# Three small jobs of the opening given to other engines, in five newly searched instruction orders

**Profiler page.** The page is one execution under the profiler, slowest core; times in us unless marked ns, Lnnn a source line. Parts: engine busy times, 40 slices in busy tenths (PEclk is TensorE's granted clock), DMA queues, the critical chain, the costliest instruction groups (busy, mean ns, idle before and its releaser), DMA issues.

```text
span 195.4 us, 4306 instructions; the slowest of 8 cores (194.8 to 195.4 us)
## 1 busy us (share of the span) xinstructions
PE 181.8 (93%) x1524; PEld 145.3 (74%) x1524; DVE 162.2 (83%) x341; ACT 103.5 (53%) x198; POOL 99.7 (51%) x142
## 2 busy tenths in 40 slices
...
GB/s 146 265 19 158 165 67 207 197 76 140 78 1 0 77 1 3 243 79 0 5 2 0 54 3 184 139 4 1 81 133 116 6 1 95 70 5 0 54 0 54
DMA packets 11860, 14.30 MB, mean 73 GB/s; under 512 B 1280, under 2 KB 10688, under 8 KB 11840
## 3 DMA queue, kind: packets, MB, share of 16 engines
...
## 4 chain that ended last, share of the span: by engine, by line
PE 64%; DVE 27%; issue 5%; ACT 1%; POOL 1%; DVEq 0%; ACTq 0%
PE ps L757 7%; DVE negm L1270 6%; PE ps L946 6%; PE ps L793 6%; PE ps L991 5%; PE ps L975 4%; PE ps L899 4%; PE ps L874 4%; PE ps L808 3%; PE ps L826 3%; PE ps L834 3%; DVE work L558 3%; PE ps L870 3%; PE ps L829 3%; DVE q_neg L547 2%
## 5 line engine op out<-in xcount | busy, mean ns | idle before, releaser
L1270 DVE TENSOR_REDUCE negm<-ps 128x4 f32<-128x768 f32 (+4 forms) x40 | 38.9, 1001 | 1.7 <-PE ps L839 0.9
L1082 ACT ACTIVATE work<-ps 128x1024 f32<-128x1024 f32 (+3 forms) x40 | 32.0, 827 | 10.4 <-PE ps L874 7.3
L681 POOL TENSOR_TENSOR ln_rs<-ln_ve,neg_half 128x1 f32<-128x1 f32 x16 | 10.3, 644 | 46.7 <-DVE ln_ve L1176 46.6
L757 PE MATMUL ps<-identb 128*128 128x512 bf16 x94 | 26.1, 407 | 2.2 <-POOLq L636 2.2
L568 POOL TENSOR_TENSOR work<-work,q_scale 128x768 f32<-128x768 f32 (+4 forms) x18 | 17.7, 986 | 18.1 <-DVE work L559 17.5
L1014 ACT ACTIVATE work<-ps 128x256 f32<-128x256 f32 (+3 forms) x38 | 16.3, 435 | 9.9 <-PE ps L899 6.3
L554 POOL TENSOR_TENSOR work<-work,q_inv 128x768 f32<-128x768 f32 (+4 forms) x18 | 17.5, 970 | 0.0
L757 PEld LDWEIGHTS ps<-identb 128*128 128x128 bf16 x94 | 9.1, 103 | 11.2 <-issue 2.2
L899 PE MATMUL ps<-work 128*32 128x256 f32 (+3 forms) x352 | 17.4, 321 | 0.0
L826 PE MATMUL ps<-rows 127*128 127x128 f32 (+3 forms) x64 | 15.7, 355 | 1.0 <-DVE negm L1270 0.7
L865 PE MATMUL ps<-rows 128*128 128x256 f32 (+1 forms) x96 | 15.9, 296 | 0.1
...
## 6 DMA issues: line engine op xcount, KB each, us to landing
...
```

The source lines that it names most:

```text
L757: pe.matmul(ps[:, bank, :], identb[:, :], repeated(identb, 4), start=True, stop=True, skip_group_check=True)
L1082: act.activation(dst, head_columns(s, n, heads)[:, :, skip:n], ACT.Exp, scale=HD ** -0.5)\
L1270: dve.tensor_reduce(dst, src, AX_X, ALU.max, negate=True).then_inc(sems["max_done"], 1)
```

**Old kernel.**

| | before |
|---|---|
| time, median of 3 | 197.18 us (197.16 to 197.2) |
| the profiled execution: time / span of the slowest core | 197.48 us / 195.4 us |
| PE busy | 181.8 us (93%) |
| VectorE (DVE) busy | 162.2 us (83%) |
| ScalarE (ACT) busy | 103.5 us (53%) |
| GpSimd (POOL) busy | 99.7 us (51%) |
| the chain that ended last | PE 64%, DVE 27%, issue 5% |

**Task.**

```python
x = x + L0_attn(layernorm(x), gamma, beta, w_qkv)     # 16 heads of 16, causal, no output projection
x = x + L0_ffn(layernorm(x), w_gate, w_up, w_down)    # 704 wide, SiLU; x, h and the weights fp4 by blocks of 16
x = x + L1_attn(layernorm(x), Wq, bq, Wk, bk, Wv, bv, Wo, bo)  # 16 heads of 16, window of 64
x = x + L1_ffn(layernorm(x), w_gate, w_up, w_down)    # 768 wide, SiLU, integer weights / 127
```

**Change tried.** The fill of `v_pad` with ones goes from a VectorE memset to a ScalarE copy, first on its list. The low part of the first of the two chunks of the layer-0 projection weights (`w0.0`) goes from VectorE to GpSimd; that of the second stays on VectorE, and `qk` and `v` wait for both through two semaphores. `unit_before` now names a step of the earlier half for the first two `u` steps of a half. All five orders are replaced. The two fills of the key rows (`kpad.0`) stand first on VectorE's list in both kernels.

```diff
 def unit_before(step):
-    return ("u", step[1], step[2] - 2) if step[0] == "u" else c_before(step, 2)
+    if step[0] == "u":
+        return ("u", step[1], step[2] - 2) if step[2] >= 2 else ("u", step[1] - 1, step[2] + 2)
+    return c_before(step, 2)
...
-        "w0": {"w0_hi": 1, "w0_lo": 1},
+        "w0": {"w0_hi": 1, f"w0_lo{i % 2}": 1},
...
 # GpSimd
+                if kind == "w0":
+                    pool.wait_ge(*at("w0_hi", step))
+                    pool.tensor_tensor(w_qkv0[1][:, i, :], w0_stage[:, i, :], w_qkv0[0][:, i, :].bitcast(F32), ALU.subtract)\
+                        .then_inc(sems["w0_lo0"], 1)
...
 # TensorE, qk and v
-                        pe.wait_ge(*at("w0_lo", ("w0", EC - 1)))
+                        pe.wait_ge(*at("w0_lo0", ("w0", 0)))
+                        pe.wait_ge(*at("w0_lo1", ("w0", 1)))
...
 # ScalarE
+                if kind == "vpad":
+                    copy(v_pad[:, :, :, :], unit[:, 0:1].unsqueeze(1).unsqueeze(1).to_broadcast([P, 2 * T, NH, 2 * HD]))\
+                        .then_inc(sems["v_padded"], 1)
...
 # VectorE
-                elif kind == "vpad":
-                    dve.memset(v_pad[:, :, :, :], 1.0).then_inc(sems["v_padded"], 1)
```

The opening of each list (the rest is permuted likewise):

```diff
 PE
-warm.10@0 tp.0.0@7 warm.1@0 tp.0.1@4 warm.13@0 qk.0.0@3 qk.0.1@0 warm.15@1 v.0@2 max.0.0.0@3 max.0.0.1@0 tp.1.0@5
-tp.1.1@2 warm.4@6 negmax.0.0@3 wt.0.0@6 wt.0.1@5 max.0.1.0@0 max.0.1.1@1 qk.1.0@4 negmax.0.1@6 max.0.2.0@3
+warm.11@0 tp.0.1@2 warm.1@0 tp.0.0@3 warm.11@0 qk.0.0@2 qk.0.1@4 v.0@7 warm.3@0 tp.1.0@0 tp.1.1@6 warm.4@1
+max.0.0.0@2 max.0.0.1@3 warm.2@1 wt.0.0@6 wt.0.1@2 negmax.0.0@4 max.0.1.0@3 max.0.1.1@6 qk.1.0@5 exp.0.0.0@2
 PE, around the first down projections
-exp.1.3.3@4 wt.5.0@1 pv.1.3.0@2 pv.1.3.1 pv.1.3.2 pv.1.3.3 u.1.2@5 out.1.3@0 u.1.3@1 hT.1.0@5 wt.5.1@0 warm.15@3
-dn.1.0@0 hT.1.1@4 warm.12@3 tpF.2.0@7 dn.1.1 warm.1@3 u.2.0@1 hT.1.2@7 u.2.1@4 dn.1.2@6 hT.1.3@1 warm.1@3 tp.2.0@3
+pv.1.3.0@3 pv.1.3.1 pv.1.3.2 pv.1.3.3 tpF.1.1@1 out.1.3@4 wt.5.0@6 wt.5.1@5 warm.1@7 u.1.2@0 u.1.3@6 hT.1.0@1
+warm.7@2 dn.1.0@2 hT.1.1@3 warm.8@4 tpF.2.0@6 warm.3@4 dn.1.1 u.2.0@4 u.2.1@1 hT.1.2@3 warm.5@0 dn.1.2@7 hT.1.3@0
 ACT
-w0.0 w0.1 tp.0.0 tp.0.1 qk.0.0 qk.0.1 wq.0.2 qpad.1.0 kpad.1.0 v.0 tp.1.0 tp.1.1 negmax.0.0 wt.0.0 wt.0.1 qk.1.0
+vpad.0 w0.0 w0.1 tp.0.0 tp.0.1 qk.0.0 qk.0.1 wq.0.2 v.0 kpad.1.0 tp.1.1 tp.1.0 wt.0.0 negmax.0.0 wt.0.1 qpad.1.0
 DVE
-kpad.0.0 kpad.0.1 ln.0.0.0 ln.0.1.0 ln.0.0.1 ln.0.1.1 tp.0.0 w0.0 tp.0.1 w0.1 tp.0.1 tp.0.0 wq.0.0 ln.1.1.0 ln.1.0.0
-qk.0.0 qk.0.1 vpad.0 ln.1.0.1 wq.0.3 ln.1.1.1 max.0.0.0 max.0.0.1 wq.1.0 max.0.1.0 max.0.1.1 qk.1.0 max.0.2.0
+kpad.0.0 kpad.0.1 ln.0.1.0 ln.0.0.0 ln.0.1.1 ln.0.0.1 tp.0.1 tp.0.0 w0.1 tp.0.0 tp.0.1 wq.0.0 ln.1.1.0 qk.0.0
+ln.1.0.0 qk.0.1 ln.1.1.1 ln.1.0.1 wq.0.3 max.0.0.0 max.0.0.1 wq.1.0 max.0.1.0 max.0.1.1 qk.1.0 max.0.2.0 max.0.2.1
 Pool
-qpad.0.0 ln.0.0.0 ln.0.1.0 wq.0.1 ln.1.0.0 qpad.0.1 ln.1.1.0 masks.0 masks.1 wq.0.4 tp.1.0 tp.1.1 wq.1.1 wt.0.0
+qpad.0.0 qpad.0.1 ln.0.1.0 ln.0.0.0 w0.0 masks.0 masks.1 wq.0.1 ln.1.1.0 ln.1.0.0 wq.0.4 tp.1.1 tp.1.0 wt.0.0 wt.0.1
```

More of the change, by code:

```diff
@@ L132 @@
     "PE": """
-warm.10@0 tp.0.0@7 warm.1@0 tp.0.1@4 warm.13@0 qk.0.0@3 qk.0.1@0 warm.15@1 v.0@2 max.0.0.0@3 max.0.0.1@0 tp.1.0@5
-tp.1.1@2 warm.4@6 negmax.0.0@3 wt.0.0@6 wt.0.1@5 max.0.1.0@0 max.0.1.1@1 qk.1.0@4 negmax.0.1@6 max.0.2.0@3
-max.0.2.1@0 exp.0.0.0@6 exp.0.0.1@5 warm.1@2 negmax.0.2@4 max.0.3.0@3 max.0.3.1@6 pv.0.0.0@2 pv.0.0.1 warm.2@0
-out.0.0@2 exp.0.1.0@0 exp.0.1.1@4 negmax.0.3@2 max.1.0.0@6 max.1.0.1@2 warm.1@5 wt.1.0@5 max.1.0.2@0 wt.1.1@7
-max.1.0.3@3 qk.1.1@5 pv.0.1.0@0 pv.0.1.1 negmax.1.0@7 max.1.1.0@3 exp.0.2.0@1 max.1.1.1@6 max.1.1.2@3 max.1.1.3@0
@@ L138 @@
[L138 to L142, removed]
@@ L143 @@
-exp.1.2.3@6 exp.1.3.0@4 pv.1.2.0@3 pv.1.2.1 pv.1.2.2 pv.1.2.3 tpF.1.1@7 exp.1.3.1@1 exp.1.3.2@5 out.1.2@0
-exp.1.3.3@4 wt.5.0@1 pv.1.3.0@2 pv.1.3.1 pv.1.3.2 pv.1.3.3 u.1.2@5 out.1.3@0 u.1.3@1 hT.1.0@5 wt.5.1@0 warm.15@3
-dn.1.0@0 hT.1.1@4 warm.12@3 tpF.2.0@7 dn.1.1 warm.1@3 u.2.0@1 hT.1.2@7 u.2.1@4 dn.1.2@6 hT.1.3@1 warm.1@3 tp.2.0@3
-tpF.2.1@0 dn.1.3 u.2.2@2 u.2.3@4 tp.2.1@0 warm.1@7 hT.2.0@7 warm.1@1 qk.2.0@1 qk.2.1@4 dn.2.0@0 hT.2.1@3 v.2@7
-warm.1@6 dn.2.1 max.2.0.0@2 max.2.0.1@4 warm.2@6 hT.2.2@1 warm.1@6 negmax.2.0@3 max.2.1.0@4 max.2.1.1@0 dn.2.2@2
@@ new lines @@
+max.0.0.0@2 max.0.0.1@3 warm.2@1 wt.0.0@6 wt.0.1@2 negmax.0.0@4 max.0.1.0@3 max.0.1.1@6 qk.1.0@5 exp.0.0.0@2
+negmax.0.1@1 max.0.2.0@4 max.0.2.1@6 exp.0.0.1@4 warm.3@0 negmax.0.2@5 max.0.3.0@6 max.0.3.1@0 exp.0.1.0@2
+exp.0.1.1@4 pv.0.0.0@7 pv.0.0.1 negmax.0.3@6 max.1.0.0@0 out.0.0@2 max.1.0.1@6 max.1.0.2@4 wt.1.0@3 wt.1.1@2
+max.1.0.3@0 pv.0.1.0@7 pv.0.1.1 qk.1.1@2 out.0.1@5 negmax.1.0@0 exp.0.2.0@3 max.1.1.0@6 max.1.1.1@0 max.1.1.2@2
+exp.0.2.1@4 exp.0.3.0@5 max.1.1.3@0 wt.2.0@7 wt.2.1@4 exp.0.3.1@6 negmax.1.1@2 max.1.2.0@0 max.1.2.1@3 max.1.2.2@6
@@ new lines @@
+max.1.2.3@0 pv.0.2.0@5 pv.0.2.1 exp.1.0.0@3 out.0.2@7 warm.1@6 negmax.1.2@6 max.1.3.0@0 pv.0.3.0@7 pv.0.3.1
+exp.1.0.1@2 out.0.3@4 exp.1.0.2@6 v.1@0 max.1.3.1@2 max.1.3.2@4 wt.3.0@6 wt.3.1@0 pv.1.0.0@7 pv.1.0.1 exp.1.0.3@1
+exp.1.1.0@2 pv.1.0.2 pv.1.0.3 exp.1.1.1@0 exp.1.1.2@2 max.1.3.3@5 out.1.0@7 pv.1.1.0@4 exp.1.1.3@0 exp.1.2.0@2
+wt.4.0@6 wt.4.1@0 pv.1.1.1 pv.1.1.2 tpF.1.0@5 negmax.1.3@3 pv.1.1.3 exp.1.2.1@6 exp.1.2.2@1 u.1.0@4 out.1.1@3
+u.1.1@1 exp.1.2.3@0 exp.1.3.0@5 pv.1.2.0@4 pv.1.2.1 pv.1.2.2 pv.1.2.3 exp.1.3.1@2 exp.1.3.2@5 out.1.2@1 exp.1.3.3@0
@@ new lines @@
+pv.1.3.0@3 pv.1.3.1 pv.1.3.2 pv.1.3.3 tpF.1.1@1 out.1.3@4 wt.5.0@6 wt.5.1@5 warm.1@7 u.1.2@0 u.1.3@6 hT.1.0@1
+warm.7@2 dn.1.0@2 hT.1.1@3 warm.8@4 tpF.2.0@6 warm.3@4 dn.1.1 u.2.0@4 u.2.1@1 hT.1.2@3 warm.5@0 dn.1.2@7 hT.1.3@0
+tp.2.0@3 warm.1@6 tpF.2.1@6 warm.1@4 dn.1.3 u.2.2@5 u.2.3@0 tp.2.1@2 hT.2.0@3 warm.1@4 qk.2.0@4 qk.2.1@5 dn.2.0@2
+hT.2.1@3 warm.8@7 dn.2.1 max.2.0.0@4 max.2.0.1@6 v.2@3 hT.2.2@0 negmax.2.0@2 max.2.1.0@4 max.2.1.1@1 dn.2.2@7
+hT.2.3@0 exp.2.0.0@5 negmax.2.1@4 max.2.2.0@1 dn.2.3 exp.2.0.1@4 max.2.2.1@2 tp.3.0@7 pv.2.0.0@5 pv.2.0.1
@@ new lines @@
+exp.2.1.0@0 tp.3.1@2 negmax.2.2@7 max.2.3.0@5 qk.3.0@2 exp.2.1.1@3 qk.3.1@0 out.2.0@4 max.2.3.1@2 pv.2.1.0@4
+pv.2.1.1 exp.2.2.0@6 out.2.1@2 negmax.2.3@1 exp.2.2.1@3 max.3.0.0@1 max.3.0.1@6 pv.2.2.0@0 pv.2.2.1 exp.2.3.0@2
+exp.2.3.1@0 out.2.2@7 negmax.3.0@4 max.3.1.0@5 max.3.1.1@0 pv.2.3.0@4 pv.2.3.1 v.3@7 exp.3.0.0@1 out.2.3@3
+exp.3.0.1@6 negmax.3.1@3 max.3.2.0@4 max.3.2.1@0 tpO.2.0@3 tpO.2.1@6 pv.3.0.1@5 pv.3.0.2 pv.3.0.3 negmax.3.2@7
+exp.3.1.0@1 exp.3.1.1@4 max.3.3.0@6 max.3.3.1@0 out.3.0@5 wo.2.0@3 wo.2.1@2 negmax.3.3@4 exp.3.2.0@0 exp.3.2.1@3
@@ L158 @@
+pv.3.1.1@7 pv.3.1.2 pv.3.1.3 exp.3.3.0@5 tpF.3.1@0 out.3.1@7 tpF.3.0@3 pv.3.2.1@4 pv.3.2.2 pv.3.2.3 exp.3.3.1@5
+c.3.0@0 out.3.2@1 c.3.1@3 pv.3.3.1@1 pv.3.3.2 pv.3.3.3 c.3.2@5 out.3.3@7 c.3.3@2 tpO.3.0@0 tpO.3.1@1 dc.3.0@6
+warm.1@4 wo.3.0@5 wo.3.1@1 c.3.4@3 c.3.5@4 dc.3.1 dc.3.2 dc.3.3 warm.4@7 tpF.4.1@4 tpF.4.0@3 dc.3.4 dc.3.5 c.4.0@0
+c.4.1@3 c.4.2@7 warm.4@2 c.4.3@0 c.4.4@7 dc.4.0@2 c.4.5@1 dc.4.1 dc.4.2 dc.4.3 warm.2@5 dc.4.4 warm.1@5 dc.4.5
 """,
     "ACT": """
-w0.0 w0.1 tp.0.0 tp.0.1 qk.0.0 qk.0.1 wq.0.2 qpad.1.0 kpad.1.0 v.0 tp.1.0 tp.1.1 negmax.0.0 wt.0.0 wt.0.1 qk.1.0
@@ L161 @@
[L161 to L170, removed]
@@ L171 @@
-c.3.0 c.3.1 h1.3.0 pv.3.3.3 h1.3.1 c.3.2 tpO.3.0 tpO.3.1 c.3.3 h1.3.2 h1.3.3 c.3.4 c.3.5 h1.3.4 h1.3.5 tpF.4.1
-tpF.4.0 c.4.0 c.4.1 h1.4.0 c.4.2 h1.4.1 h1.4.2 c.4.3 c.4.4 h1.4.3 c.4.5 h1.4.4 h1.4.5
+vpad.0 w0.0 w0.1 tp.0.0 tp.0.1 qk.0.0 qk.0.1 wq.0.2 v.0 kpad.1.0 tp.1.1 tp.1.0 wt.0.0 negmax.0.0 wt.0.1 qpad.1.0
+qk.1.0 wload.2 negmax.0.1 wq.1.2 exp.0.0.0 kpad.1.1 exp.0.0.1 bload.0 exp.0.1.0 negmax.0.2 exp.0.1.1 pv.0.0.1
+negmax.0.3 qpad.1.1 wt.1.0 wt.1.1 wq.2.2 pv.0.1.1 wload.3 negmax.1.0 qk.1.1 exp.0.2.0 bsplit.0 exp.0.2.1 bload.1
@@ new lines @@
+exp.0.3.0 wt.2.0 wt.2.1 exp.0.3.1 wload.4 wq.3.2 pv.0.2.1 exp.1.0.0 negmax.1.1 negmax.1.2 bsplit.1 pv.0.3.1
+exp.1.0.1 exp.1.0.2 v.1 wt.3.0 wt.3.1 wq.4.2 exp.1.0.3 exp.1.1.0 wload.5 pv.1.0.3 exp.1.1.1 exp.1.1.2 exp.1.1.3
+exp.1.2.0 wt.4.0 tpF.1.0 negmax.1.3 pv.1.1.3 wt.4.1 exp.1.2.1 exp.1.2.2 u.1.0 wq.5.2 u.1.1 exp.1.2.3 exp.1.3.0
+pv.1.2.3 exp.1.3.1 exp.1.3.2 exp.1.3.3 pv.1.3.3 tpF.1.1 wt.5.0 wt.5.1 u.1.2 u.1.3 hT.1.0 hT.1.1 tpF.2.0 biases.0
+hT.1.2 u.2.0 u.2.1 hT.1.3 tp.2.0 tpF.2.1 u.2.2 tp.2.1 u.2.3 hT.2.0 qk.2.0 qk.2.1 hT.2.1 hT.2.2 negmax.2.0 hT.2.3
@@ new lines @@
+negmax.2.1 exp.2.0.0 exp.2.0.1 tp.3.0 pv.2.0.1 tp.3.1 negmax.2.2 exp.2.1.0 qk.3.0 exp.2.1.1 qk.3.1 pv.2.1.1
+negmax.2.3 exp.2.2.0 exp.2.2.1 pv.2.2.1 exp.2.3.0 exp.2.3.1 negmax.3.0 pv.2.3.1 exp.3.0.0 negmax.3.1 exp.3.0.1
+pv.3.0.3 tpO.2.0 negmax.3.2 tpO.2.1 exp.3.1.0 exp.3.1.1 negmax.3.3 exp.3.2.0 exp.3.2.1 pv.3.1.3 exp.3.3.0 tpF.3.1
+tpF.3.0 pv.3.2.3 exp.3.3.1 c.3.0 c.3.1 h1.3.0 pv.3.3.3 h1.3.1 c.3.2 tpO.3.0 tpO.3.1 c.3.3 h1.3.2 h1.3.3 c.3.4 c.3.5
+h1.3.4 h1.3.5 tpF.4.1 tpF.4.0 c.4.0 c.4.1 h1.4.0 c.4.2 h1.4.1 h1.4.2 c.4.3 c.4.4 h1.4.3 c.4.5 h1.4.4 h1.4.5
@@ L173 @@
 """,
     "DVE": """
```

(32 more changed lines are left out.)

12 lines of the change are left out of this document (6 added, 6 removed).

**Estimate beforehand.** VectorE was taken to set the pace until the first projection, with VectorE (from 36 us) and TensorE (around 150 us) saturated later. Sum: 197.18 - 0.8 (opening) - 0.4 (padding) = 196.0 us, between 194.8 and 197.5.

**Effect.** The kernel needs nearly the same time, 0.48% more.

| | before | after the change |
|---|---|---|
| time, median | 197.29 us (20 executions, 197.12 to 197.62) | 198.59 us (20 executions, 197.02 to 211.75) |
| ratio to before | | 1.0048, 95% interval 1.0027 to 1.0069 |
| profiled execution: time / slowest core | 197.48 / 195.4 us | 199.56 / 197.6 us |
| spans of the eight cores there | 194.8 to 195.4 us | 192.5 to 197.6 us |
| cores with a mean granted clock under 0.995 | 0 of 176 (22 executions beside the experiments) | 45 of 128 (16 executions) |

The ratio is half a per cent up, though most cores are faster: over the executions of the last line the mean span of a core is 194.35 us against 195.03 before, but that of the slowest core is 196.26 against 195.42, and in every one of the 16 the slowest core was one with a reduced clock. The metric takes the slowest of eight, so a delay that strikes one core in three is paid in full.

The account below looks back on a forecast made before the run.

Parts of the forecast that it names:

- an opening 0.8 us earlier: Opening, up to the first projection: one 0.95 us weight subtraction leaves VectorE's path, so the projection starts about 0.8 us earlier.
- 0.4 us for the padding: VectorE before the first scores arrive: of the 1.76 us removed there, a quarter counts as gain, 0.4 us.
- nothing counted for the new orders: Orders elsewhere in the kernel: counted as no gain or loss, with an uncertainty of about 1 us either way.
- GpSimd has nothing urgent then: GpSimd in the opening: free for the moved subtraction, which should be done well ahead of the first projection.
- its cost on GpSimd: Moved subtraction in the opening: about 1.5 us, from a subtraction-like operation of the same shape there (1.49 us).
- ScalarE's padding delays nothing: ScalarE's start: padding of about 1.90 us against 1.69 us idle; first weight copy about 0.2 us later, unnoticed on the path.
- The way to the other side: After 20 us: reordered lists open waits on saturated VectorE and TensorE, costing 2 us, ending at 198.0; slower outcomes 0.18.

**Why the prediction was wrong.**

The forecast was 196.0 us, 0.6% faster, from an opening 0.8 us earlier and 0.4 us for the padding, with nothing counted for the new orders. Measured was 198.59 us, with a ratio of 1.0048 (1.0027 to 1.0069) to the kernel before: slower. Two steps failed: that the new orders count as nothing, and that GpSimd's subtraction is out of everyone's way.

The main cause is a DMA whose place in ScalarE's order the forecast did not look at when it counted the new orders as nothing. The new order issues the 512 KB load of the second attention's first weights about 4 us earlier, among the row DMAs of the second half, which lay out its queries and keys anew (28.4 us against 32.5 on core 2). The slowest of these rows then lands 5.1 to 7.0 us after its issue (at most 2.7 us with that load alone put back), TensorE waits 0.7 to 2.6 us for it, and on the cores that wait longest its clock then falls from 1.00 to 0.50 for a few microseconds. Putting that one load back, alone, took the ratio from 1.0048 to 0.9995; where the moved subtraction was back on VectorE already, it took it from 1.0091 to 0.9929, that is from 199.37 to 196.26 us. Mending the opening alone won nothing: with the subtraction alone put back the kernel took 199.37 us (1.0091), with its start alone held back 198.60 (1.0044). The Trainium skill (DMA: Bandwidth & Descriptors, section Issuing engines are not separate DMA queues) says that DMAs of different engines run on the same 16 DMA engines and interleave; the trace agrees, since the load is on ScalarE's queue, the rows on SyncE's, and the rows land in 2.7 us at most with the load alone put behind them.

The second cause is the step "GpSimd has nothing urgent then", by which its subtraction would be done well ahead of the projection, 0.8 us early. GpSimd had nothing urgent, but VectorE had. On the four cores of the profiled execution where the first weight copy was done early enough, GpSimd began its subtraction at 7.36 us, 0.06 us ahead of VectorE's second normalisation, which then took 2.03 us instead of 0.41. On these four the projection started at 12.41 to 13.65 us and on the other four at 11.18 to 12.16, instead of 10.8 as forecast or 11.6 as before. The forecast took the start of the weight copy from one core; before the change it ranged from 4.85 to 7.08 us over the eight. The stall costs time once the load is out of the way: with load and subtraction both put back the kernel took 196.26 us (0.9929), with the load alone 197.54 (0.9995).

Started after the normalisations, the same subtraction is harmless and the projection starts at 11.40 us on most cores: 0.2 us earlier than before, not 0.8. VectorE does get to its other weight subtraction 0.75 us earlier, but GpSimd's overlaps it, and it takes 1.40 us instead of 0.95. So the term was mis-sized even where the step is mended, and so was its cost on GpSimd, 1.80 us and not 1.5. That kernel, with the load back, took 195.56 us (0.9909). That it ends near the forecast of 196.0 us does not confirm the sum, whose terms measured otherwise.

The forecast that ScalarE's padding delays nothing held: on core 2 its first weight copy started at 5.43 us against 5.36.

The padding's term, 0.4 us, had the right sign and was far too small. With the padding back on VectorE, and the subtraction and the load back too, the kernel took 198.76 us against 196.26: 2.5 us. It was taken as work in slack; but in the new TensorE order the transposes of the second half, which need VectorE's normalisation, stand ahead of the first scores, and behind the padding TensorE idled 1.94 us and the clock of five cores fell. This price is that of the new orders, with the padding at its old place in VectorE's list; in the old orders it was not measured.

"The new orders elsewhere I count as nothing" failed the other way too. With load and subtraction back, the projection starts at 11.61 us as before, yet the first score matmul comes at 18.15 us on core 2 against 19.49, and the mean core spans 193.17 us against 195.03. This gain is that of the new orders and the moved padding together: with the padding back as well, the mean core spans 195.76 us. The way to the other side that the prediction named, a score block that arrives late and costs 2 us, is what happened, in the row DMAs; it had 0.18 for all slower outcomes. And the sum was made for a typical core: after the change the mean core was 0.7 us faster, while the slowest, which is the time, was 0.8 us slower.

That fewer filler matmuls (83 instead of 94) alone let the clock fall was tested and is not the cause: with 83 and both stalls out, none of 40 cores fell. Why one core's clock falls after an idle stretch and another's does not after one as long (core 1 idled as long in the opening as core 5) was not tried. Nor was it tried why this load delays the rows so much: before the change a 384 KB load on the same queue, issued 1.3 us ahead of the first row, left the slowest row of each core landing in 3.0 to 3.8 us.
